# A branch prefetch hint at the head of each turn of the layer loop, on four engines

**Profile.** How to read it: one execution, slowest core, us unless ns; L and a number is a source line. 1 busy time by engine, 2 the same in 40 slices (tenths; PEclk the granted TensorE clock), 3 DMA queues, 4 the chain that set the end, 5 groups by cost and what they waited for, 6 DMA issues and landing times.

```text
span 4366.1 us, 169503 instructions
## 1 busy us (share of the span) xinstructions
PE 3908.6 (90%) x69444; PEld 2744.4 (63%) x69444; DVE 2756.9 (63%) x4939; ACT 2682.7 (61%) x5560; POOL 3002.4 (69%) x1858
## 2 busy tenths in 40 slices
PE   7889999999999999977999999999999998265975
PEld 5556666676666766744766666666666665153645
DVE  5566666676766666734667676677676764623751
ACT  5657666676666767644676666767666675133752
POOL 0088888888888888814988888888888884611011
PEclk9999999999999999979999999999999998577987
DMA  2033433434334344311344343443433432031004
GB/s 68 2 86 90 112 97 95 110 93 107 97 95 104 96 105 102 93 46 42 96 102 104 92 111 93 103 108 92 108 98 96 108 92 55 0 104 27 2 13 127
DMA packets 349837, 367.90 MB, mean 84 GB/s; under 512 B 58738, under 2 KB 285299, under 8 KB 348787
## 3 DMA queue, kind: packets, MB, share of 16 engines
q1 hardware_dynamic: 338834, 348.59, 31.4%
q0 software_dynamic: 2048, 4.20, 0.3%
q10 hardware_dynamic: 8160, 3.93, 0.3%
HBM read 246.79 MB, written 109.71 MB: 82 GB/s over the span
## 4 chain that ended last, share of the span: by engine, by line
PE 38%; DVE 4%; ACT 4%; issue 3%; POOL 2%; DMA 1%; DVEq 0%; POOLq 0%; ACTq 0%
PE banks L328 6%; PE banks L356 4%; PE banks L369 4%; PE banks L416 3%; PE banks L460 3%; PE banks L312 2%; PE banks L295 2%; PE banks L401 2%; PE banks L454 1%; PE banks L386 1%; PE banks L1382 1%; ACT arena L996 1%; PE banks L1402 1%; DVE arena L619 1%; PE banks L923 1%
## 5 line engine op out<-in xcount | busy, mean ns | idle before, releaser
L690 POOL TENSOR_TENSOR arena<-arena 128x512 f32<-128x512 f32 x768 | 959.6, 1270 | 414.6 <-DVE arena L619 235.2
L695 POOL TENSOR_TENSOR arena<-arena 128x1024 f32<-128x1024 f32 x384 | 906.0, 2359 | 30.1
L692 POOL TENSOR_TENSOR arena<-arena 128x1024 f32<-128x1024 f32 x384 | 907.5, 2363 | 0.0
L619 DVE SCALAR_TENSOR_TENSOR arena<-arena,banks 128x512 f32<-128x512 f32 x768 | 493.5, 684 | 503.8 <-ACT arena L502 500.9
L328 PE MATMUL banks<-w_qk,arena 128*128 128x512 f32 x1536 | 734.5, 601 | 16.0 <-DVE arena L719 10.6
L470 ACT COPY arena<-banks 128x512 f32<-128x512 f32 x384 | 224.3, 584 | 656.8 <-PE banks L416 656.7
L612 DVE TENSOR_REDUCE arena<-arena 128x8 f32<-128x512 f32 x768 | 494.0, 679 | 86.1 <-ACT arena L486 84.2
L486 ACT ACTIVATE arena<-banks 128x512 f32<-128x512 f32 x768 | 441.3, 593 | 62.5 <-PE banks L328 50.5
L416 PE MATMUL banks<-ident,arena 128*128 128x128 f32 x3072 | 425.3, 282 | 28.6 <-POOL arena L695 20.5
L328 PEld LDWEIGHTS banks<-w_qk,arena 128*128 128x128 f32 x1536 | 276.4, 193 | 271.4 <-issue 271.4
L586 DVE TENSOR_REDUCE arena<-banks 128x8 f32<-128x512 f32 x384 | 264.0, 687 | 212.5 <-PE banks L312 212.1
(11 more groups left out here) (217 smaller groups left out, 6519.4 us busy)
## 6 DMA issues: line engine op xcount, KB each, us to landing
v_rows<-arena SPq DMA_DIRECT2D x1536, 64.0 KB
arena<-v_rows SPq DMA_DIRECT2D x768, 128.0 KB
arena<-v_rows SPq DMA_DIRECT2D x768, 112.0 KB
arena<-in_moe_w SPq DMA_DIRECT2D x30, 515.5 KB, 3.8
w_qk<-in_stack_qk SPq DMA_DIRECT2D x48, 256.0 KB, 3.0
w_v<-in_stack_v SPq DMA_DIRECT2D x48, 128.0 KB, 3.3
w_o<-in_stack_o SPq DMA_DIRECT2D x12, 512.0 KB, 3.9
w_w<-in_stack_w SPq DMA_DIRECT2D x12, 341.0 KB, 3.1
```

The costliest lines, as they stand in the source:

```text
L619: last = nc.vector.scalar_tensor_tensor(qn[:, :, tile], rn, 1e12, bank(M, tile).rearrange("p (h q d) -> p h q d", h=GH, q=2), ALU.min, ALU ...
L690: nc.gpsimd.tensor_tensor(f.sined[:, :, :, half, :], x[:, :, :, 1 - half, :], sines[:, :, mine].unsqueeze(1).to_broadcast([D, GH, 4, DH // ...
L692: nc.gpsimd.tensor_tensor(rot, x.rearrange("p h t a d -> p h t (a d)"), cosines.unsqueeze(1).to_broadcast([D, GH, 4, DH]), ALU.mult).then_ ...
L695: nc.gpsimd.tensor_tensor(rot, rot, f.sined.rearrange("p h t a d -> p h t (a d)"), ALU.add).then_inc(S.rotated, 1)
```

**Old kernel.**

- time, median of 3 runs: 4368.49 us (4365.13 to 4369.94)
- span of the profiled execution: 4366.1 us
- TensorE matmul busy: 3908.6 us (90%)
- GpSimd busy: 3002.4 us (69%)
- VectorE busy: 2756.9 us (63%)
- ScalarE busy: 2682.7 us (61%)
- mean granted TensorE clock: 0.953 of full speed

**Computes.**

```python
for i in range(DEPTH):            # DEPTH = 6, 16 heads of 64, windows of 32 tokens
    x = attn_layer(shift_tokens(x), Wqkv[i], q_scale[i], k_scale[i], Wo[i]) + x
    x = ffn_layer(shift_tokens(x), ln_g[i], ln_b[i], W1[i], b1[i], W2[i], b2[i]) + x

x = x + causal_attention(layernorm(x))
x = x + stack(layernorm(x))
x = x + single_head_attention(layernorm(x))
x = x + stack(layernorm(x))
x = x + lead_attention(layernorm(x))
x = x + moe(layernorm(x))
x = x + binarised_attention(layernorm(x))
x = x + moe(layernorm(x))
```

**Modification.** At the head of the loop body each of the four engines gets one more instruction, a branch prefetch hint, which names the compare-and-branch at the bottom of the same turn and its taken side, the head of the loop. The first argument of `Fori`, its bounds, the body and the branch stay as they were. The loop has five turns in each stack.

```diff
     pair_steps(M, eng, m, base, 3, step)
-    with eng.Fori(base + 1, base + DEPTH) as layer:
+    with M.nc.Fori(base + 1, base + DEPTH, engines=(eng.engine,), hint_back_edge=True) as layer:
         pair_steps(M, eng, m, layer, 0, step)
         pair_steps(M, eng, m, layer, 1, step)
         pair_steps(M, eng, m, layer, 2, step)
```

**Predicted.** TensorE was taken to bound the layer loops. From 4368 us, a 19 us ceiling less 4 us for two exits and 1 us for turns not wholly healed gave 4354 us, range 4346 to 4368 us.

**Effect.** About level: a run takes 0.39% less time than it did.

| | before | after |
|---|---|---|
| time, median of 5 runs each | 4368.07 us (4365.13 to 4369.94) | 4350.49 us (4346.81 to 4355.6) |
| ratio after/before, 95% interval | | 0.9961 [0.9949, 0.9973] |
| span of the profiled execution | 4366.1 us | 4349.1 us |

The changed kernel is 17.6 us faster (0.4%), with an interval that leaves out 1. The profiled spans differ by 17.0 us. The first block answers to the earlier trace rows: line L238 of the changed kernel on TensorE's sequencer, whole span and then 700 to 2300 us, with the branches of the other three engines.

What follows compares the result with a forecast made beforehand.

Steps and rivals of the forecast that it cites:

- The pacemaker: Layer loop, both stacks: TensorE, busy 266.75 of 273.80 us per turn, sets the pace; a bubble costs almost its full length.
- The two bubbles, and that both go: TensorE behind first-loop jumps: weight loads start 1.14 us late, stand 2.35 us after 23 more; early target naming removes both.
- The second stack's bubbles: Second layer loop, TensorE behind a jump: only the first bubble is there, 1.16 us.
- The ceiling of 19 us: Both layer loops: most the hint can save, 14.8 us in the first plus 4.2 us in the second.
- The exits: Last turn of each loop: the hint points the wrong way; 1 to 3.7 us possible, 2 us charged each.
- the 1 us kept back for turns not wholly healed: Layer loops: 1 us taken off the expected gain for turns the hint would not fully heal.
- The rival: Loop jumps: hint brings nothing in time; 4368 us if ignored, about 4375 us at worst; no separate chance given.

**Why the time fell by 17.6 us, and which steps of the prediction held.**

The main cause: on each taken jump to the head of the layer loop, TensorE ran out of queued work and stood until the code at the head had been fetched. Its branch took 3.7 to 4.7 us, eight times. With the target named at the start of the turn it takes 0.37 to 0.48 us. The ten turns of the two loops went from 2756.1 to 2730.6 us, 25.5 us less; the two exits gave back 6.3 us of it. With the hint on TensorE alone the kernel took 4352.27 us against 4369.64 us before; with it on the three other engines only, 4371.10 us; with an empty instruction in its place, 4371.04 us.

- **The pacemaker.** Said: TensorE paces the loop, so a bubble at the turn is paid almost in full. Held. A turn lost 3.6 us behind the first jump (276.6 us against 273.0 us with the hint), of which the two gaps of the weight loads make 1.14 - 0.33 + 2.35 = 3.2 us. VectorE's unexplained waits of 16.2 us went away without a gain when only the other three engines were hinted.

- **The two bubbles, and that both go.** Said: the jump itself is one, and the block of code behind the target the second, which is asked for earlier when the branch is done at once. Held, but for one small gap of 0.56 us that is left at one of the eight jumps. TensorE's instruction queue, the one whose packets change in number with TensorE's hint alone, shows it. Both kernels begin a packet 3.7 or 3.8 us ahead of the first jump; before, two more follow 1.7 and 4.8 us behind the branch, and with the change the next comes 1.4 us behind it, still under cover of sixteen queued loads. Over the run it takes 570 packets before and 562 where every jump and both exits are told right, one fewer for each of the eight jumps: so before, the packet ahead of the jump was one that the jump had no use for. With two more instructions in each turn, the second bubble came one load earlier in the first loop and two loads earlier in the second, so it marks a place in the code and not a moment of the work. The Trainium skill, page "Runtime: NRT & Kernel Launch", section "Instruction fetch mechanics", says that code is refilled in blocks of 16 KiB and that a taken branch to code outside the blocks at hand has to wait for a fetch. The trace agrees: packets of 16,384 bytes, and a stall of about 4 us per taken branch.

- **The second stack's bubbles: misread.** Said: in the second stack only the first bubble is there. It has both. Behind its first jump TensorE stood 1.16 us and then, after 64 loads of L295 and 52 of L312, 1.11 us more; the other three jumps have 1.11 to 1.37 us at the same place. Less the 0.33 us that every turn has, the two gaps of the four jumps add up to 7.8 us, and 7.8 us is what the second loop gained.

- **The ceiling of 19 us: mis-sized.** The first loop was priced by its four later turns against its first, 273.7 us, and the second loop by 1372.7 us against five such turns: 14.8 + 4.2 = 19 us. Measured were 17.7 + 7.8 = 25.5 us. The step that failed is the reference turn. One turn without a jump before it was taken as exact (by its two times, 482.0 and 755.8 us, it lasted 273.8 us, with which the ceiling is 18 us); the ten turns of the changed kernel average 273.06 us, and the first turns of three kernels whose TensorE carries no hint lasted 273.8, 273.1 and 272.4 us. 0.64 us too much, counted ten times, is 6.4 us, the whole shortfall. It weighed most in the second loop, where the predicted loss was only 4.2 us; the gaps of the weight loads there, had both been added up, give 7.8.

- **A term that was not in the sum.** Two of the jumps also cost granted clock. Just behind the bubbles at 1040 and 1318 us TensorE ran part of the time at half its speed, and eight loads of L416 that take 0.85 us at full clock took 1.57 and 1.32 us. Windows over these places in the kernel before:

```profile
1041.00:1045.00 4.00, 4.00 (x81) 3.19 (x75) 1.98 (x3) 1.65 (x3) 1.90 (x1) 0.57 0.23 67
1318.50:1322.00 3.50, 3.37 (x115) 3.20 (x115) 1.44 (x3) 0.36 (x1) 2.84 (x2) 0.58 0.13 35
```

  The third-last column is the granted clock, 0.57 and 0.58; full speed is 2.4 GHz, and the lower level 1.2. No such stretch is left in either loop of the changed kernel. In these two turns TensorE was busy for 268.2 and 268.0 us, against 266.5 in the turn behind the first jump, so about 3 us of the 25.5 came back this way. The later turns' average already held this loss, so it did not make the forecast wrong, but it was not seen as a cause.

- **The exits.** Said: a hint that points back misleads the last turn; 2 us each, 4 together. Right in kind, too small in size: 2.5 us at the first exit and 3.8 us at the second, 6.3 us (1.5 and 3.2 with the hint on TensorE alone, so the size varies by up to 1 us). With the hint told from a register that the last turn falls through, TensorE's new gaps of 0.74 us and 0.23 + 2.30 us vanished, and the first exit cost 0.7 us and the second 0.2 us up to the same operation. With an empty instruction instead of the hint, the first exit cost 0.2 us.

- **The rest.** 3.1 us of the difference between the two profiles lie in the last 166 us, more than 550 us behind the second exit. The kernel with the hint on the other engines only, whose code for TensorE is that of the kernel before, shows the same 3.1 us there (166.0 us against 162.9 from VectorE's 4,851st operation to its last), and the one with the empty instruction has 161.0 us. So TensorE's hint is not needed for it; each kernel has one profile, and the cause stays open.

- **The sum.** Predicted 4354 us, 14 us less than before (19 - 4 - 1); measured 4350.49, 17.6 us less, and 17.0 us between the two profiles. The ceiling was 6.5 us too low, the 1 us kept back for turns not wholly healed was not needed (the 0.56 us gap that stayed is in the 25.5), the exits were 2.3 us too cheap, and stretches outside loops and exits add 3.1 - 0.9 = 2.2 us: 14 + 6.5 + 1 - 2.3 - 2.2 = 17.0. The forecast landed within 4 us because its errors partly cancelled, and that much of it is luck. The rival, that a hint given a whole turn ahead of its branch brings nothing in time, is refuted: it was given 273 us ahead and served all eight jumps.

**What to carry to other kernels.**

For a loop whose body is large, look at the branch of the engine that paces it: if the taken ones last microseconds and the fall-through under a tenth, the difference, less the work queued in front of it and plus a second gap one code block later, is about what a hint brings. Add up every gap behind every jump in each loop, further than the first group of loads. Count turns against exits: here a turn behind a jump was 1.7 to 5.4 us longer than the hinted average and an exit cost 2.5 and 3.8. As an estimate from these figures, a loop of two turns, with one jump and one exit, would gain about 2 us in the first stack and lose about 2 in the second. Price a small loss per turn against the mean of several undisturbed turns, not against one.

**What the runs showed of the hardware that was not expected.**

- A branch that is mispredicted is not slow itself: the fall-through took 88 ns with the wrong hint. Its price comes later, as a gap of 0.74 us after 30 loads of L295 at one exit, and one of 2.30 us after 59 loads of L312 at the other. The packets suggest why: at the first exit one begins 2.0 us behind the branch that a rightly told exit doesn't need.
- The same jump cost 4.3 us more per turn than a hinted one in the first loop (four turns of 277.4 us on average against 273.06) and only 1.8 us in the second (274.85 us), although the branches lasted the same 4 us. In the kernel before, the second bubble comes behind 31 loads in the first loop and is 2.3 to 2.9 us long; it comes behind 124 loads in the second and is 1.1 to 1.4 us long. What a jump costs depends on where in the code its target stands.
- The hint was given 273 us ahead of its branch, but the code was not fetched then: the packet began 3.8 us ahead of the first jump, where one began before as well.
- In the kernel before, a bubble of 2.9 us in an otherwise full TensorE was followed by a stretch at half clock at one jump, one of 2.3 us at another, and none followed the bubbles of 2.35 and 2.9 us at two others, so the clock's loss behind such a gap is not the same each time. With the hint on the other three engines only, and with the empty instruction, all four jumps of the first loop were followed by such a stretch (granted clock 0.50 or 0.51). None followed a jump of the second loop, with its shorter bubbles, in any of the three kernels.
